# Field group 5: which two of the four chunks look it up by one-hot matmuls

## The diff under test

Group 5 is picked for chunks 0 and 3 and gathered for 1 and 2; before, it was picked for 0 and 1 and gathered for 2 and 3. The 24 remaining blocks of chunk 1 are spread over chunk 0's pairs 13 to 47, two in every three pairs; chunk 3's ten blocks of group 5 run in chunk 3's own pairs 5 to 11, every other one of them built by VectorE. Group 5 is first used in pair 12. The helper functions now carry the chunk that a block belongs to.

```diff
-KINDS = ["PPGPGPGGGG"] * 2 + ["PPGPGGGGGG"] * (CHUNKS - 2)
+KINDS = ["PPGPGPGGGG"] + ["PPGPGGGGGG"] * (CHUNKS - 2) + ["PPGPGPGGGG"]
 PICK_S = [s for s in range(GROUPS) if KINDS[0][s] == "P"]
-GATHER_S = [s for s in range(GROUPS) if KINDS[-1][s] == "G"]
+GATHER_S = [s for s in range(GROUPS) if KINDS[1][s] == "G"]
...
-PICK_AT = [{13 + n + n // 12: [(min(n // 8, 3), n - 8 * min(n // 8, 3))] for n in range(34)},
-           {p: [(g, v)] for g, at in enumerate((6, 30, 40)) for v, p in enumerate([*range(at, at + 4), *range(at + 5, at + 9)])}]
+PICK_AT = [{13 + 3 * n // 2: [(1, n // 8, n % 8)] for n in range(24)}]
+for _c in range(1, CHUNKS - 1):
+    PICK_AT.append({p: [(_c + 1, g, v)] for g, at in enumerate((6, 30, 40))
+                    for v, p in enumerate([*range(at, at + 4), *range(at + 5, at + 9)])})
+
+PICK_AT.append({5: [(3, 3, 0)], 6: [(3, 3, 1), (3, 3, 2)], 7: [(3, 3, 3)], 8: [(3, 3, 4), (3, 3, 5)], 9: [(3, 3, 6)],
+                10: [(3, 3, 7), (3, 3, 8)], 11: [(3, 3, 9)]})
...
 def picks_at(c, p):
 
-    return PICK_AT[min(c, 1)].get(p, []) if c + 1 < CHUNKS else []
+    c, p = c + p // NP, p % NP
+    return PICK_AT[c].get(p, []) if c < CHUNKS else []
...
     if c == 0:
         return g < 2 or v % 4 != 1
+    if g == 3:
+        return v % 2 == 0
     return v % 4 == 0
...
-                    for g, v in picks_at(c, p):
-                        pick(c + 1, g, v)
+                    for k, g, v in picks_at(c, p):
+                        pick(k, g, v)
```

More of the change, by code:

```diff
@@ L146, in side_uses @@
                 out += [("mlp", c - 1, n) for n, places in enumerate(MLP_PLACES) if places[0] == p]
-            out += [("pick", c + 1, g) for g, v in picks_at(c, p) if v == 0]
+            out += [("pick", k, g) for k, g, v in picks_at(c, p) if v == 0]
     return out
@@ L476, in _ @@
                                 mlp_step(c - 1, n, side_ps[:, :])
-                    for g, v in picks_at(c, p):
+                    for k, g, v in picks_at(c, p):
                         if v == PICK_V[g] - 1:
[L479 to L482, removed]
+                            cols_out(k, g)
+                    for k, g, v in picks_at(c, p + HOT_LEAD):
+                        if not by_vector(k, g, v):
+                            hots(k, g, v)
             sums_out(CHUNKS - 1)
@@ L595, in _ @@
                         cols(*COLS_AT[c][p])
-                    for g, v in picks_at(c, p + VECTOR_LEAD):
-                        if by_vector(c + 1, g, v):
-                            hots(c + 1, g, v)
+                    for k, g, v in picks_at(c, p + VECTOR_LEAD):
+                        if by_vector(k, g, v):
+                            hots(k, g, v)
                     if c > 0 and p in LN_AT:
```

## What the kernel has to compute

```python
e = jnp.stack([tbl_f[ids[:, f]] for f in range(40)], axis=1)   # 2048 x 40 x 32; tables of 1000 to 125000 rows
xi, xj = e[:, idx_i, :], e[:, idx_j, :]                        # all 780 pairs of fields
t = jnp.einsum('bpe,pef->bpf', xi, W)                          # W: 780 x 32 x 32
p = jnp.einsum('bpf,bpf->bp', t, xj)
h = p @ dense_w + dense_b                                      # 780 -> 16
z = layernorm(h) * gamma + beta
h = relu(concatenate([z, dense_ctx], axis=1) @ W_top1 + b_top1)
h = relu(h @ W_top2 + b_top2)
y = h @ W_top3
```

## The kernel as it stood

| | us |
|---|---|
| Median of 3 runs | 597.76 |
| Profiled execution: own time / span | 596.42 / 594.6 |
| TensorE / VectorE busy | 569.3 / 531.9 |
| ScalarE / GpSimd busy | 300.7 / 402.3 |
| Start of `h_sums` (L389) of chunks 0, 1, 2, 3 | 176.7, 313.1, 449.7, 576.6 |
| One ScalarE pass for a one-hot block, L377 / L380 | 1.991 / 1.911 |

### Profiler output for the unedited kernel

How to read it: one execution, slowest core, us unless ns; L and a number is a source line. 1 busy time by engine, 2 the same in 40 slices (tenths; PEclk the granted TensorE clock), 3 DMA queues, 4 the chain that set the end, 5 groups by cost and what they waited for, 6 DMA issues and landing times.

```text
span 594.6 us, 12450 instructions
## 1 busy us (share of the span) xinstructions
PE 569.3 (96%) x5333; PEld 163.6 (28%) x5335; DVE 531.9 (89%) x516; ACT 300.7 (51%) x222; POOL 402.3 (68%) x421
## 2 busy tenths in 40 slices
PE   2799998999999999999999999999999999999996
PEld 1232222222223222223223222222222222222223
DVE  6999998989999988799999988799999998799972
ACT  3564899899916920199925931089941101000012
POOL 6777777777777777777777777777777777750000
PEclk9999999999999999999999999999999999999999
DMA  8495211201010021001120010000000000000000
GB/s 237 147 294 137 50 16 49 49 15 49 14 53 14 14 50 14 14 15 49 14 50 17 14 51 14 14 16 13 14 15 16 14 14 14 15 12 0 1 1 1
DMA packets 19751, 23.80 MB, mean 40 GB/s; under 512 B 8801, under 2 KB 16433, under 8 KB 19441
## 3 DMA queue, kind: packets, MB, share of 16 engines
q1 hardware_dynamic: 6224, 16.00, 8.5%
q0 software_dynamic: 13344, 6.90, 7.9%
q10 hardware_dynamic: 128, 0.11, 0.1%
HBM read 23.03 MB, written 0.07 MB: 39 GB/s over the span
## 4 chain that ended last, share of the span: by engine, by line
PE 78%; DVE 8%; ACT 7%; issue 5%; DMA 1%; SPq 0%; DVEq 0%; ACTq 0%
PE t_ps L655 29%; PE h_ps L672 25%; PE side_ps L640 11%; DVE u L512 5%; PE side_ps L706 4%; PE t_ps L662 4%; ACT hot L377 3%; ACT hot L380 3%; PE side_ps L703 2%; DVE hot L551 1%; PE t_ps L781 1%; PE t_ps L640 1%; DMA iota_sb<-in_iota 1%; DVE parts L541 0%; DVE x_rows L536 0%
## 5 line engine op out<-in xcount | busy, mean ns | idle before, releaser
L512 DVE TENSOR_TENSOR u<-t_ps,x_cols 128x1024 f32<-128x1024 f32 x400 | 465.1, 1215 | 40.8 <-PE t_ps L655 36.8
L289 POOL DMA_INDIRECT x_rows<-in_table,index x416 | 401.4, 965 | 127.9 <-issue 126.5
L655 PE MATMUL t_ps<-x_cols,w_sb 32*128 32x512 f32 x1440 | 227.4, 640 | 2.6 <-ACT x_cols L358 1.3
L672 PE MATMUL h_ps<-u,dw 128*16 128x512 f32 x1600 | 212.8, 595 | 0.2
L377 ACT ACTIVATE hot<-wide,iota_sb 128x2048 bf16<-128x2048 f16 x66 | 131.4, 1991 | 16.1 <-PE side_ps L640 14.2
L380 ACT ACTIVATE hot<-hot 128x2048 bf16<-128x2048 bf16 x66 | 126.1, 1911 | 2.1
L655 PEld LDWEIGHTS t_ps<-x_cols,w_sb 32*128 32x128 f32 x1440 | 71.2, 182 | 162.7 <-DVE u L512 84.4
L640 PE MATMUL side_ps<-hot,parts 128*32 128x512 bf16 x1296 | 88.5, 387 | 14.9 <-DVE hot L551 11.7
L672 PEld LDWEIGHTS h_ps<-u,dw 128*16 128x16 f32 x1600 | 38.1, 95 | 97.7 <-issue 60.9
L640 PEld LDWEIGHTS side_ps<-hot,parts 128*32 128x32 bf16 x1296 | 26.6, 96 | 101.1 <-issue 57.1
L420 ACT ACTIVATE hid<-side_ps,b_sb 128x512 f32<-128x512 f32 x6 | 4.1, 689 | 70.5 <-PE side_ps L706 70.5
(11 more groups left out here) (53 smaller groups left out, 80.7 us busy)
## 6 DMA issues: line engine op xcount, KB each, us to landing
wide<-wide_scratch SPq DMA_DIRECT2D x14, 512.0 KB
x_rows<-in_table,index POOLq DMA_INDIRECT x416, 2.4
x_rows<-in_pick_tables SPq DMA_DIRECT2D x3, 512.0 KB, 6.1
dw<-in_dense_w SPq DMA_DIRECT2D x4, 336.0 KB, 11.0
w_sb<-in_w_pairs SPq DMA_DIRECT2D x1, 1216.0 KB
w_sb<-in_w_pairs SPq DMA_DIRECT2D x1, 960.0 KB, 15.5
w_sb<-in_w_pairs SPq DMA_DIRECT2D x1, 704.0 KB, 9.5
x_rows<-in_pick_tables SPq DMA_DIRECT2D x1, 640.0 KB, 4.2
```

Of the source, the lines that this page charges most:

```text
L289: pool.indirect_dma_start(x_rows[:, ring_of(c, s), n, :], None, table, bass.IndirectOffsetOnAxis(ap=index[:, j, c, n:n + 1], axis=0),).the ...
L512: nc.vector.tensor_tensor(u[:, n % U_RING], t_ps[:, n % T_RING], x_cols[:, g:g + 1, :].to_broadcast([128, 2, CB]), ALU.mult).then_inc(u_ok, 1)
L655: last = nc.tensor.matmul(t_ps[:, n % T_RING, i, :], w_sb[rows, at:at + ROW], x_cols[rows, x_of(c, a), :], start=True, stop=True)
L672: last = nc.tensor.matmul(h_ps[32 * r:32 * r + DENSE, :], dw[:, 4 * p + r, :], u[:, n % U_RING, i, :], start=p == 0, stop=p == NP - 1)
```

## On the chip

Change in run time: +1.0%.

| | before | after |
|---|---|---|
| Median, us (7 runs each, side by side) | 598.76 (596.94 to 599.56) | 603.79 (601.98 to 607.07) |
| Ratio, 95% interval | | 1.0101 [1.0085, 1.0117] |
| Profiled execution: own time / span | 596.42 / 594.6 | 607.07 / 605.2 |
| Start of `h_sums` of chunks 0, 1, 2, 3 | 176.7, 313.1, 449.7, 576.6 | 171.6, 308.5, 454.5, 587.2 |
| Length of chunks 1, 2, 3 | 136.4, 136.6, 126.9 | 136.9, 146.1, 132.6 |

The kernel became 1% slower. The table shows where the time goes: chunk 0 ends 5.1 us earlier, chunk 1 takes 0.5 us more, chunk 2 takes 9.5 us more and chunk 3 5.7 us more.

The account below looks back on a forecast made before the run. The prediction took GpSimd's gathers, one group (20 us) later up to chunk 2's last, to bound the kernel whatever chunk 0 gained: 597.8 + 2.3 + 6 = 606 us, 605 with slack taken up by the rings, range 599.5 to 610.

Parts of the forecast that it names:

- The place that pins the kernel: Chunk 2's group 7: its last gather lands at about 373.1 us, transposed before at 370.8; kernel 2 to 3 us later from there.
- the 2.3 us of the sum: Term added to 597.8 us for the late gather landing at chunk 2's group 7.
- Where the gain is spent: Chunks 1 and 2: chunk 0's gain, about 9 us, is spent in waits of VectorE for gathers.
- Chunk 0: Ten picked blocks leave, worth some 4 us; seven also needed two ScalarE passes; chunk 0 ends about 9 us earlier.
- Chunk 3: Ten blocks in pairs 5 to 11, 4 us at 0.41 us each; with the other costs there, taken as 6 us.
- the wait on the variance step: Chunk 3: the first block waits for the variance step's ScalarE operation, about 1.4 us, behind squares and a table load.
- The other side: Rings absorb late gathers, chunk 0's 9 us reach the end, chunk 3 costs only 5: 594 us; chance of faster 0.07.
- The sum: Whole kernel: 597.8 + 2.3 + 6 = 606 us, and 605 with some slack taken up by the rings.

## Looking back

### Why the prediction was right, and where its steps were off

The forecast was 605 us with a range of 599.5 to 610; measured were 603.79 us and 1.0% more than before. The main cause of the slowdown is that GpSimd's gathers, one queue without a pause, land one group, 20 us, later from chunk 1's group 6 on, and that VectorE, and behind it TensorE, waits for them. With 15 of the 16 gathers of chunk 1's group 5 left out, and all else as changed, the kernel took 596.4 us, ratio 0.998. The whole account, by ratios on 598 us: chunk 0's relief -7.5 us (590.25 us with that part alone and no gather late), chunk 3's own ten blocks +6.3 us (596.4 less 590.25 us), late gathers +7.2 us (603.8 less 596.4 us). These are the steps from one kernel to the next, so they add up to +6.0 us by construction; what the traces show of each stands below.

- **The place that pins the kernel.** The forecast counted back from the last gather that chunk 2's group 7, the 18th of 26, would land at 373.1 us, where its transpose had started at 370.8 us, and that from there on the kernel stands 2 to 3 us later whatever chunk 0 gained. The place held; the landing came out some 0.8 us earlier, its last gather being issued at 369.9 us and landing 2.4 us later. The transpose started at 372.7 us in one trace of the changed kernel, at 372.8 us with TensorE's clock kept, and at 375.6 us in the other trace. In the kernel before, with every gather from chunk 1's group 6 on put one group later and nothing else changed, it started at 371.8 us, though chunk 0 ended at 176.0 instead of some 170 us. From it to the end of chunk 2 took 79.0 us in the first of the changed kernel's traces named here (451.73 less 372.71), as before (449.71 less 370.79, 78.9). The size did not hold: at the end of chunk 2 the kernel stood 2.0 and 4.8 us later than before in its two traces, and 1.1 us (450.8 us) where the clock was kept. So the landing alone is worth less than the 2.3 us of the sum, and a clock loss that the forecast lacked made it up; that the term comes near the 2.0 us of one trace is luck. The forecast also let the late gathers end with chunk 2; by the order of the queue chunk 3's groups 2 and 4 are one group later as well, and nobody waited for them.
- **Where the gain is spent.** The forecast said in waits of VectorE for gathers. Right, but only 4.3 or 5.9 us went so: 1.1 or 2.7 us ahead of chunk 1's group 7 and 3.2 us ahead of chunk 2's group 6. The rest went in a way that the forecast lacked: TensorE, idle for 2.6 us behind VectorE, fell to half clock for 7 to 13 us. In the shorter case the next gather would have been waited for anyhow, so it cost little; in the longer one it pushed group 7 to 375.6 us, 2.9 us later than in the other trace. With matmuls put into the idle time the clock stayed at 1.00 in the one trace taken, and the kernel took 603.2 us, a gain too small to be told from none.
- **Chunk 0.** It was forecast to end 9 us earlier, without ten of its picked blocks. This term was mis-sized: the traces give 5.1 to 7.1 us. From group 5's copy at pair 12 to the chunk's end the time fell from 108.1 to 102.3 us. The two ScalarE passes per block no longer hold the pairs there, but in the changed kernel TensorE was busy in 119.6 of the 120 us from 60 to 180, which leaves the rest of the forecast gain no room. The error did not reach the end: by the end of chunk 1 both traces stood at 308.5 us, though chunk 0 had ended 2.0 us apart.
- **Chunk 3.** Its own ten blocks were forecast at 6 us; 5.7 us were measured (126.9 to 132.6 us, and to 132.6 us also with no gather late). The blocks in the changed kernel, its timeline of TensorE:

```profile
466.02 0.83 PE L650 MATMUL side_ps<-hot,parts 128*32 128x512 bf16 x12
...
468.71 1.48 PE L650 MATMUL side_ps<-hot,parts 128*32 128x512 bf16 x24
...
472.07 0.83 PE L650 MATMUL side_ps<-hot,parts 128*32 128x512 bf16 x12
...
485.84 0.83 PE L650 MATMUL side_ps<-hot,parts 128*32 128x512 bf16 x12
```

  From the block of pair 5 to that of pair 11 went 19.8 us, 3.3 us a pair. Between the transposes of groups 4 and 6 (in pairs 5 and 15) the chunk took 29.5 us instead of 24.9; 1.1 us more were lost before the first of them, where 1.4 us had been forecast for the wait on the variance step.
- **The other side.** The strongest way to a faster kernel was that the late gathers cost nothing and 594 us come out. They did cost, 7.2 us; and with the gathers in time the kernel ran in 596.4 us, 2.4 us above that price, since chunk 0 gains less than the 9 us that it counts on.
- **The sum.** It was 606 us, taken down to 605 for slack, of which 8.3 us were the change. The spans of the two traces are 7.8 and 10.6 us longer than that of the kernel before, the ratio gives only 6.0 us: the traced execution of the kernel before was 2.3 us faster than its median (596.42 against 598.76 us). Terms read from it and added to a median come out too high; why its other executions took longer is not shown, as they left no trace.

So the mechanism, the late gathers that swallow chunk 0's gain, was right and is shown. Two sizes were off: chunk 0's gain, which the late gathers made irrelevant, and the cost of the landing, which came out near the forecast only with a clock loss that nobody had foreseen.

### What to carry to other kernels

A queue that runs without a pause has a timetable, and a change that inserts one item into it moves every later item by the item's length (here 20 us). Write down landing against first use for each item, before and after, and take the gain of any earlier stage only up to the smallest slack, the time that an item lies ready before its use. Moving a group's look-ups from the first stage to the last keeps the count of gathers and still uses up the slack in between. Where a wait leaves TensorE idle for microseconds, price the clock too.

### What the runs showed of the hardware

- TensorE idle for 2.6 us was followed by a granted clock of 0.50 in both traces of the changed kernel, for about 13 us in one and 7 us in the other; idle for 3.5 us, in the kernel before with late gathers, by 10 us. TensorE's own matmuls then took 1.8 times as long (1.09 to 1.96 us, 1.05 to 1.91 us). The length of the idle stretch does not decide it alone: near 48 us TensorE stood idle for 1.3 us in all seven traces, and in three of them the granted clock fell to 0.50 for about 3.4 us behind it; near 28 us it stood idle for about 2.0 us in all seven, and the clock fell behind it in one.
- Indirect DMAs of 128 rows left GpSimd every 1.25 us (medians: 0.95 us for one and 0.30 us between), so 16 of them bring 512 rows of four fields in 20 us (22 us near the kernel's start), and one landed 2.4 us after issue in the median, 2.2 to 4.2 us in all, in each of the seven traces. The page "DMA: Bandwidth & Descriptors" of the Trainium skill, under "Issuing engine by pattern", gives indirect transfers to GpSimd, and in this kernel's traces all of them stand on that one engine.
